# Filler matmuls on a blank tile in place of the identity, and one fewer before the first transposes

### What does this kernel compute?

```python
def ffn(x, gate_w, gate_b, w1, b1, w2, b2):          # 8 experts, the best 2 of a token weigh
    scores = x @ gate_w + gate_b
    topk_s, topk_i = jax.lax.top_k(scores, 2)
    comb = jnp.zeros_like(scores).at[arange(n)[:, None], topk_i].add(topk_s)
    h = jnp.maximum(jnp.einsum('nd,edh->neh', x, w1) + b1, 0.0)
    eo = jnp.einsum('neh,ehd->ned', h, w2) + b2
    return jnp.einsum('ne,ned->nd', comb, eo)

def attn(x, u, w, tmk, tmv, tmr, Wk, Wv, Wr, Wo, bo):
    x_sh = jnp.pad(x, ((0, 0), (1, 0), (0, 0)))[:, :-1, :]
    k = (x * tmk + x_sh * (1 - tmk)) @ Wk.T
    v = (x * tmv + x_sh * (1 - tmv)) @ Wv.T
    r = sigmoid(x * tmr + x_sh * (1 - tmr)) @ Wr.T
    return (scan(k, v, u, w) * r) @ Wo.T + bo        # a, b carried over time, a / b out

# x is (8, 1024, 128); D = expert width = 128
x = x + 0.5 * ffn(layernorm(x), ...)
x = x + attn(layernorm(x), ...)
x = x + 0.5 * ffn(layernorm(x), ...)
```

### What was edited?

VectorE clears a 128x128 tile, `blank`, as its first instruction. The fillers multiply this tile by itself in place of the identity. The first five wait for `blank` and no longer for the identity, whose wait now stands behind them. The one filler behind the wait for the reciprocal root, directly ahead of the first transposes, is dropped; the other counts (1, 2, and 2 after the transposes) stay.

```diff
-BUSY = {"ident": 5, "x": 0, "stats": 1, "moments": 2, "rstd": 1, "turn": 2}
+BUSY = {"blank": 5, "x": 0, "stats": 1, "moments": 2, "rstd": 0, "turn": 2}
...
+        blank = sb("blank", [P, P])
...
+        blank_set = sem("blank_set")
...
         @block.vector
         def _(dve):
+            nc.vector.memset(blank[:], 0.0).then_inc(blank_set, 1)
             nc.vector.memset(yT[:, 0:1], 0.0).then_inc(first_zero, 1)
...
             def keep_busy(times, bank=O[0]):
 
                 for _ in range(times):
-                    nc.tensor.matmul(bank[:, 0:P], ident[:], ident[:], start=True, stop=True)
-
+                    nc.tensor.matmul(bank[:, 0:P], blank[:], blank[:], start=True, stop=True)
+
+            pe.wait_ge(blank_set, 1)
+            keep_busy(BUSY["blank"])
             pe.wait_ge(ident_made, 1)
-            keep_busy(BUSY["ident"])
             pe.wait_ge(x_in[0], 16)
```

### What does the profiler show before the change?

How to read it: one execution, slowest core, us unless ns; L and a number is a source line. 1 busy time by engine, 2 the same in 40 slices (tenths; PEclk the granted TensorE clock), 3 DMA queues, 4 the chain that set the end, 5 groups by cost and what they waited for, 6 DMA issues and landing times.

```text
span 80.6 us, 1982 instructions; the slowest of 8 cores (79.8 to 80.6 us)
## 1 busy us (share of the span) xinstructions
PE 74.5 (92%) x584; PEld 71.5 (89%) x584; DVE 67.1 (83%) x264; ACT 59.5 (74%) x177; POOL 49.2 (61%) x107
## 2 busy tenths in 40 slices
PE   1998799999999999999998999999999999999930
PEld 1997699999999999899997997989999999999920
DVE  0446699998799998999999999999998856659890
ACT  6123679639999997599999698699899999770500
POOL 6730427208880889739898364229699999975400
PEclk9999999999999999999999999999999999999999
DMA  1769800000000000000000000000000000100032
GB/s 24 178 172 297 271 33 0 12 0 0 0 0 4 0 0 12 0 0 0 0 0 12 0 0 0 0 0 0 0 8 0 0 0 4 65 0 0 12 130 65
DMA packets 2235, 2.62 MB, mean 33 GB/s; under 512 B 384, under 2 KB 1840, under 8 KB 2224
## 3 DMA queue, kind: packets, MB, share of 16 engines
q1 hardware_dynamic: 1728, 2.23, 9.0%
q10 hardware_dynamic: 496, 0.26, 1.6%
HBM read 1.96 MB, written 0.52 MB: 31 GB/s over the span
## 4 chain that ended last, share of the span: by engine, by line
PE 79%; DMA 8%; ACT 4%; DVE 3%; SPq 2%; issue 1%; DVEq 0%
PE O L1006 36%; PE Z L977 10%; PE Z L981 9%; DMA w_f<-w 8%; PE Z L978 8%; PE TR L938 3%; PE TR L1037 2%; PE AT L1023 2%; PE AT L1025 2%; DVE OUT L803 2%; PE SM L953 2%; PE AT L1030 2%; ACT S L591 1%; PE SM L961 1%; PE SM L952 1%; PE SM L990 1%
## 5 line engine op out<-in xcount | busy, mean ns | idle before, releaser
L1006 PE MATMUL O<-w_f,H 128*128 128x128 f32 x252 | 33.1, 277 | 0.2 <-ACT H L628 0.2
L1006 PEld LDWEIGHTS O<-w_f,H 128*128 128x128 f32 x252 | 30.5, 191 | 0.9 <-issue 0.7
L628 ACT ACTIVATE H<-Z,pack 128x256 f32<-128x256 f32 x64 | 26.1, 492 | 2.4 <-PE Z L981 2.4
L977 PE MATMUL Z<-y_hi,w_hi 128*128 128x256 f32 x64 | 20.3, 317 | 0.5 <-DVE w_lo L677 0.5
L981 PE MATMUL Z<-y_lo,w_hi 128*128 128x256 f32 x64 | 18.3, 285 | 0.0
L978 PE MATMUL Z<-y_hi,w_lo 128*128 128x256 f32 x64 | 18.0, 281 | 0.0
L591 ACT ACTIVATE S<-O,comb 128x128 f32<-128x128 f32 x56 | 15.8, 401 | 0.6 <-PE O L1006 0.4
L526 POOL TENSOR_TENSOR fold<-S 128x256 f32<-128x256 f32 x19 | 13.8, 730 | 3.6 <-ACT S L591 2.0
L977 PEld LDWEIGHTS Z<-y_hi,w_hi 128*128 128x128 f32 x64 | 12.1, 190 | 1.0 <-issue 0.9
L981 PEld LDWEIGHTS Z<-y_lo,w_hi 128*128 128x128 f32 x64 | 12.0, 188 | 0.2
L978 PEld LDWEIGHTS Z<-y_hi,w_lo 128*128 128x128 f32 x64 | 12.1, 190 | 0.0
(11 more groups left out here) (104 smaller groups left out, 140.5 us busy)
## 6 DMA issues: line engine op xcount, KB each, us to landing
w_f<-w SPq DMA_DIRECT2D x1, 512.0 KB, 7.5
X<-x SPq DMA_DIRECT2D x3, 128.0 KB, 7.2
out<-OUT SPq DMA_DIRECT2D x3, 128.0 KB, 2.0
att_T<-att_w SPq DMA_DIRECT2D x1, 320.0 KB, 7.5
w_f<-w SPq DMA_DIRECT2D x2, 128.0 KB, 3.7
w_f<-w SPq DMA_DIRECT2D x1, 256.0 KB, 6.7
X<-x ACTq DMA_DIRECT2D x1, 128.0 KB, 4.2
out<-OUT SPq DMA_DIRECT2D x1, 64.0 KB, 1.6
```

The costliest lines, as they stand in the source:

```text
L628: last = nc.scalar.activation(h_slot(j)[:, n], z_bank(j)[:, n], ACT.Relu, bias=b1_col[:, e:e + 1])
L977: nc.tensor.matmul(z, w1_hi[:, e], y_hi[f][:, n], start=True, stop=False)
L1006: last = nc.tensor.matmul(out_bank(j, b // TILES)[:, b * P:(b + 1) * P], h_slot(j)[:, b * P:(b + 1) * P], w2_f[:, e], start=True, stop=True)
```

### What were the times without the change?

| | |
|---|---|
| median of 3 runs | 82.59 us (82.33 to 82.63) |
| profiled execution, its time | 82.42 us |
| its span, slowest core (core 1) | 80.6 us |
| spans of cores 0 to 7 | 80.1, 80.6, 79.9, 80.3, 79.8, 79.9, 80.1, 79.8 us |
| TensorE busy (matmuls) | 74.5 us (92%) |
| VectorE, ScalarE, GpSimd busy | 67.1, 59.5, 49.2 us |
| filler matmuls (line 915) | 22 records, 5.0 us busy, mean 409 ns |

### What happened to the run time?

The kernel now needs 2.9% more time.

The changed kernel took 84.85 us as the median of 4 runs (84.75 to 85.17), the kernel before 82.60 us (82.33 to 82.63) on the same chip. The ratio is 1.029, 95% interval 1.025 to 1.032: slower by 2.3 us, where 82.3 us was predicted.

The account below looks back on a forecast made before the run. The chain was taken to run through fillers and transposes on core 0, through the expert weight load on core 1. Half of 0.4 us and a little more gave 82.59 - 0.3 = 82.3 us, range 81.8 to 82.8 us.

Parts of the forecast that it names:

- The sum: Slowest of eight cores: 82.59 - 0.3 = 82.3 us, from perhaps half of 0.4 us and a little for runs without late load.
- the earlier transposes: First transposes on TensorE: no filler in front, begin near 5.1 us in place of 5.45 us, 0.35 us earlier.
- some 0.1 us before the statistics: TensorE after the first ten filler records: idles some 0.1 us until the statistics of x are done.
- the core that ended last: Core 1: a matmul at 9.83 us waits for expert weights, loaded to 8.78 us and split; the gain vanishes there.
- The strongest way to the other side: TensorE idling puts off its faster rate; work of 7 to 9 us runs up to 1 us longer, 83.3 us; slower 0.12.
- the idle time before the transposes: TensorE directly ahead of the first transposes: idles some 0.4 us, which might put off its faster rate.
- The gain off the slowest core's path: Earlier start and transposes: 0.3 to 0.5 us on core 0, lost on core 1 in a longer wait for expert weights.

### Why was the prediction wrong?

The prediction was 82.3 us, with 81.8 to 82.8 us as its range. The changed kernel took 84.85 us against 82.60 us.

- **The main cause.** TensorE's five early fillers (ten records) now end near 3.55 us, before the statistics of x are done (3.79 to 4.37 us on seven of eight cores), and the next filler waits for them. In the profiled execution TensorE idled 0.38 to 0.96 us there on these seven, and on them it did not reach its upper level until 11 to 14 us; before the change it had by 8.3 us on every core. With seven early fillers in place of five and the rest of the change kept, the kernel took 82.09 us, and none of 32 core spans was over 81 us (23 of 32 with the change). The kernel before with two of its five early fillers taken away, and so an idle stretch at the same place, took 84.35 us.
- **The step that failed.** The sum, 82.59 us less 0.3 us for the earlier transposes, gave the idle time before the statistics no cost. I had put it at "some 0.1 us before the statistics" and weighed the harm only as a side case. Alone, with the dropped filler put back, the idle stretch made the kernel take 84.55 us where the kernel before took 82.18 us beside it: 2.4 us where the sum had nothing. And the earlier transposes came on one core alone: at 5.13 us on core 3, as forecast, but at 5.71 to 6.29 us on the seven others, against 5.66 to 6.15 us before.
- **The size of the idle time** was worked out from the core that ended last. On that core the statistics began at 2.85 us, the earliest of all eight; on the others of the same trace they began at 3.03 to 3.63 us. The ten records last 2.50 us, so from 1.05 to 3.55 us; the statistics take 0.49 us and the next filler starts 0.15 us behind them. That gives 0.1 to 0.7 us on the seven other cores. The trace of before held these numbers, and I read them on one core. The rest of the 0.38 to 0.96 us came with the one profiled execution of the changed kernel, where x landed later (statistics at 3.31 to 3.88 us); whether it did so in the other three runs no trace shows.
- **The strongest way to the other side** was, for the idle time before the statistics, the right mechanism: it puts off the faster rate. (For the idle time before the transposes, named with it, no harm was seen.) But it got a chance of 0.12, and its price of up to 1 us was too small, because I ended the slow stretch at 9 us. On core 7 it reached past 12 us: 33 matmul records from 8.0 to 14.4 us against 53 on the core that was not late, and 3.2 us of span.
- **The dropped filler** was priced as a gain, transposes 0.35 us earlier. It is a second cause of loss. Taken alone from the kernel before it gave 83.11 us as a median: one or two of eight cores near 81.4 us in three runs of four. The four late cores seen in traces with this filler dropped and the early fillers starting as late as before have no idle time ahead of the transposes, so idle time is not how it acts; how it does stays open.
- **The two causes together** do more than either alone. With the dropped filler put back into the changed kernel 4 of 32 cores are late, with the drop alone 4 of 32, with both 23 of 32. In time the idle stretch weighs more: with the filler put back the kernel still takes 84.55 us as a median, as one late core in eight, at 82.6 to 82.8 us, sets the time, and the late cores of the drop alone end at 81.3 to 81.4 us.
- **The blank tile** as an operand costs nothing that was seen: 83.27 us with it and 83.11 us with the identity, in kernels with the same fillers that start them at 1.75 and 1.66 us; and 82.09 us with it when the gap is filled.
- **The gain off the slowest core's path** was forecast rightly in one part. The fillers started at 1.05 us, as worked out. With the idle time filled, the early start and the earlier transposes brought nothing that can be told from none (82.09 us, ratio 0.998, 0.991 to 1.004), and the slowest core waited for the expert weights until 8.93 us, as said of the core that ended last before. The forecast of 0.3 us for that was not borne out.

What the runs do not separate is idle time from the amount of filler work. The kernel before with none of its early fillers starts TensorE at 3.52 to 4.07 us, has no idle stretch from there to the transposes, and takes 84.31 us with 23 of 32 cores late. So too little TensorE work ahead of the first transposes does the same harm without an interruption. With as many fillers as before and an interruption (the filler put back), three runs of four still lost 2 us and more, so the number of fillers alone is not the cause either.

That a core misses the early rise is partly chance: with three early fillers on the kernel before, in one execution, two cores of the same program idled 0.62 and 0.64 us, and one ended at 80.1, the other at 82.2 us. The Trainium skill says in "TensorE: Matmul & The Clock Gate", section "Part 1: The HAM clock gate", that the clock follows how busy the engine has been recently, and that the monitor runs freely, so that the same kernel spends a varying number of matmuls at the lower level. The runs agree: the changed kernel with the dropped filler put back gave 82.75 us and then 84.5 to 84.7 us. What exactly decides between the two on a core stays open; no run here settles it.

### What carries over to other kernels?

Fillers that keep TensorE busy have to reach, on the core where the data comes last, the point where the data is used; when they are moved earlier, their number has to grow by the same time (here from five to seven for a start 0.6 us earlier). Where the slowest of eight cores is the metric, read the arrival of data on all cores and not on one. A filler directly ahead of real work looks like a pure delay on the timeline, but judge it by the rate of the matmuls that follow.

### What was not expected of the hardware?

- Small differences in TensorE's work before 6 us decide how often the matmuls speed up late: an idle stretch of 0.2 to 1.0 us, or one filler fewer. A core that misses the early rise pays 1.4 to 3.3 us (late cores end at 81.3 to 83.3 us, others near 80 us).
- Work without a pause does not secure the early rise. With the early fillers left out, TensorE started at 3.58 us on one core and reached its upper level by 7.5 us, and started at 3.88 us on another and ran without idle time at the lower level until past 12 us.
- Late cores come in clusters: 81.3 to 81.4 us almost throughout with the dropped filler alone, 81.7 to 83.3 us mostly with idle time before the statistics or with no early fillers.
- The granted clock in the records stayed at 1.00 in every stretch of core 7 up to 20 us, while expert matmuls there started every 0.21 us and later every 0.12 us. That column says nothing of this change of rate; the spacing of equal matmuls does.
